# A four-layer transformer kernel: the last layer behind its self-attention as two threads of 128 tokens

### What is the reference?

```python
def layer3(x, c, context, ...):
    shift_a, scale_a, gate_a, shift_m, scale_m, gate_m = split(silu(c) @ W_mod + b_mod, 6)
    q, k, v = heads(modulate(ln(x), shift_a, scale_a) @ W_qkv + b_qkv)
    x = x + gate_a * (softmax(q @ k.T * scale) @ v @ W_proj + b_proj)      # self-attention, 512 keys
    q_c = heads(ln(x) @ W_qc + b_qc)
    k_c, v_c = heads(ln(context) @ W_kvc + b_kvc)                           # 77 context rows
    x = x + softmax(q_c @ k_c.T * scale) @ v_c @ W_cproj + b_cproj          # cross-attention
    h = gelu(modulate(ln(x), shift_m, scale_m) @ W_mlp1 + b_mlp1)           # 128 -> 512
    return x + gate_m * (h @ W_mlp2 + b_mlp2)
```

### Which lines change?

Behind the self-attention of layer 3 the 256 tokens are cut into two threads: g = 0 keeps the first tile of 128 tokens, and g = 1, whose own tokens are no longer needed, takes the second with half 1's buffers (`hT`, `U`, `HB`, `EX`, `PXT`), banks 2, 3, 4 and semaphores. Each thread has four units of cross-attention instead of eight, and a store of its own. The cross values, `up` and `out` matmuls load their weights once for each thread. In this part an `xturn` waits for the copy of the one before it (before: of the one two before), since each thread has a single bank for it. The `warm` steps change their bank: none are placed between the second thread's first `xturn` and the first thread's `up`. The costs by which the scheduler orders these steps are new.

```diff
+def units(l):
+    return 8 if l < 3 else 4
 def cross_steps(l, g):
     s = norm_steps(l, g, 1)
-    for u in range(8 + TURN_BEHIND):
+    behind = TURN_BEHIND if l < 3 else TURN_BEHIND - 1
+    for u in range(units(l) + behind):
...
     for l in range(1, NL):
         for g in range(G if l + 1 < NL else 1):
             attends += attend_steps(l, g)
+        for g in range(G):
             halves[g] += tail_steps(l, g)
...
-                    if u > (l == 3):
-                        need(("xturn", l, g, u), ("xturn", l, g, u - 1 - (l == 3)))
+                    if u:
+                        need(("xturn", l, g, u), ("xturn", l, g, u - 1))
             need(("out", l, g, 0), ("gates", l))
-            if l:
+            if l == 3 and g:
+                need(("rows_out", 3, 1, 0), ("rows_out", 3, 0, 0))
+            elif l:
...
                 bank = 0
+                if ("xturn", 3, 1, 0) in seen:
+                    bank = 5 if ("up", 3, 0, 2) in seen else None
...
+        def count(l, br=1):
+            return 1 if l == 3 and br else TG
+        def tokens(l, g, br=1):
+            a = g if count(l, br) == 1 else TG * g
+            return xs[:, a:a + count(l, br), :]
...
-            return (1, 2)[m % 2] if l == 3 else 1
+            return (1, 0)[g] if l == 3 else 1
...
-            def store():
-                sp.wait_ge(S["x", 0], 3 * NL)
-                sp.dma_start(out.rearrange("(t p) c -> p t c", p=P), xs[:, 0:TG, :]).then_inc(S["stored"], 16)
-                sp.wait_ge(S["stored"], 16)
+            def store(t):
+                sp.wait_ge(S["x", t], 3 * NL)
+                sp.dma_start(out.rearrange("(t p) c -> p t c", p=P)[:, t:t + 1, :], xs[:, t:t + 1, :]).then_inc(S["stored"], 16)
+                if t:
+                    sp.wait_ge(S["stored"], 32)
...
-                out_of(U[g][:, :, :].rearrange("p k n -> p (k n)"), PS[:, src, :], S["u", g])
+                if l == 3:
+                    rows_ = PS[:, src, :].rearrange("p (k n) -> p k n", k=2)
+                    out_of(U[g][:, :, 0:P], rows_[:, :, 0:P] if c or g == 0 else rows_[:, :, P:2 * P], S["u", g])
...
-                for t in range(TG):
+                for t in range(count(l)):
                     ins = mm(PS[:, bank, P * t:P * t + P], hT[g][:, P * t:P * t + P], wo)
...
-                    ins = mm(PS[32 * (hd % 4):32 * (hd % 4) + 32, bank, LG * half:LG * half + LG],
-                             VX[:, l % 2, 32 * hd:32 * hd + 32], r[:, hd, :], start=s == 0, stop=s == 1,
+                    ins = mm(PS[32 * (hd % 4):32 * (hd % 4) + 32, bank, LG * half:LG * half + n],
+                             VX[:, l % 2, 32 * hd:32 * hd + 32], r[:, hd, 0:n], start=s == 0, stop=s == 1,
```

More of the change, by code:

```diff
@@ L123 @@
            "texp": 9.0, "pick": 9.0, "xexp": 9.0, "tcopy": 9.0}
+LAST_COST = {("rows_out", False): [(AC, 0.4)], ("rows_turn", False): [(PE, 0.3)], ("over", False): [(DV, 0.55)],
+             ("over_turn", False): [(PE, 0.22), (AC, 0.28)], ("out", False): [(PE, 0.4)], ("add", False): [(DV, 0.3)]}
+LAST_COST.update({(name, True): stages for (name, _), stages in LAST_COST.items()})
+LAST_COST.update({("stats", True): [(DV, 0.6), (PL, 0.7)], ("norm", True): [(DV, 0.35)],
+                  ("turn", True): [(PE, 0.22), (AC, 0.38)]})
 def cost_of(step):
@@ L158, in cost_of @@
         c = [(PE, 1.0), (AC, 0.44)]
+    if len(step) > 3 and step[1] == 3 and (name, step[3]) != ("stats", 0) and (name, step[3] > 0) in LAST_COST:
+        c = LAST_COST[name, step[3] > 0]
     if name == "gate_rows" and step[1] < 3:
@@ L164, in cost_of @@
         c = [(PE, 0.93), c[1]]
+    if step[:2] == ("xvalues", 3):
+        c = [(PE, 1.2)]
+    if step[:2] == ("up", 3):
+        c = [(PE, 0.7), (AC, 0.35)] if step[-1] % 2 == 0 else [(AC, 0.35)]
+    if step[:2] == ("down", 3):
+        c = [(PE, 1.1)]
     if name == "values" and step[1] == 0:
@@ L275, in forward_steps @@
     return norm_steps(l, g, 2) + [("up", l, g, m) for m in range(4)] + [("down", l, g), ("add", l, g, 2)]
+def units(l):
+    return 8 if l < 3 else 4
 def cross_steps(l, g):
     s = norm_steps(l, g, 1)
-    for u in range(8 + TURN_BEHIND):
-        if u < 8:
+    behind = TURN_BEHIND if l < 3 else TURN_BEHIND - 1
+    for u in range(units(l) + behind):
+        if u < units(l):
             s.append(("xscores", l, g, u))
-        if u >= TURN_BEHIND:
-            s.append(("xturn", l, g, u - TURN_BEHIND))
+        if u >= behind:
+            s.append(("xturn", l, g, u - behind))
     return s + [("xvalues", l, g)]
@@ L290, in cross_sides @@
     s = [("tcopy", 0, g, u) for u in range(8)]
-    for l in range(1, NL if g == 0 else NL - 1):
-        for u in range(8):
+    for l in range(1, NL):
+        for u in range(units(l)):
             s += [("xsub", l, g, u), ("xexp", l, g, u)]
@@ L299, in tail_steps @@
     s = out_steps(l, g, 0) + cross_steps(l, g) + out_steps(l, g, 1) + forward_steps(l, g)
-    return s + (front_steps(l + 1, g) if l + 1 < NL else [("store",)])
+    return s + (front_steps(l + 1, g) if l + 1 < NL else [("store", g)])
 def maxima_steps(l, g, kh=None):
@@ L367, in all_steps @@
             maxima += maxima_steps(l, 1) + [("max_parts", l, 1, None), ("max_turn", l, 1, None)]
-    store = halves[0].pop()
+    stores = [h.pop() for h in halves]
     picks = topk_steps(0) + topk_steps(1)
@@ L421, in all_steps @@
     for l in range(NL):
-        for g in range(G if l + 1 < NL else 1):
+        for g in range(G):
             need(("xscores", l, g, 0), ("ctx_products", l, 3))
-            need(("xvalues", l, g), ("ctx_values", l), ("xturn", l, g, 7))
-            for u in range(8):
+            need(("xvalues", l, g), ("ctx_values", l), ("xturn", l, g, units(l) - 1))
+            for u in range(units(l)):
                 side = "xsub" if l else "tcopy"
@@ L474, in all_steps @@
         seen.add(step)
-    return with_tables(s + [store], idle)
+    return with_tables(s + stores, idle)
 def with_tables(steps, idle):
@@ L595, in build, with normed, stats_done @@
         BANK_P = (4, 2, 7, 7)
+        def count(l, br=1):
[3 more added lines that the diff above has]
+            return xs[:, a:a + count(l, br), :]
+        def normed(k):
+            return TG * k if k <= 10 else TG * 10 + k - 10
+        def stats_done(k):
+            return 5 * k if k <= 10 else 50 + 3 * (k - 10)
         def chain(l, g):
@@ L798, in stats @@
                 k = 3 * l + br
-                pool.wait_ge(S["ln", g], 5 * (k + 1))
-                g_.tensor_tensor(rstd[g][:, :], ve[g][:, :], mhalf[:, :], ALU.pow).then_inc(S["rs", g], 1)
+                n = count(l, br)
+                pool.wait_ge(S["ln", g], stats_done(k + 1))
+                g_.tensor_tensor(rstd[g][:, 0:n], ve[g][:, 0:n], mhalf[:, 0:n], ALU.pow).then_inc(S["rs", g], 1)
             def bias_rows_():
@@ L810, in bias @@
             def bias(l, g, c):
-                pool.wait_ge(S["xn", g], TG * (3 * l + c + 1))
+                pool.wait_ge(S["xn", g], normed(3 * l + c + 1))
                 if l == 1:
@@ L816, in bias @@
                     pool.wait_ge(S["bias_made"], (1, None, 2, 3)[l])
-                xh = xs[:, TG * g:TG * g + TG, :]
-                g_.tensor_tensor(xh, xh, BR[:, BIAS_AT[l, c], :].unsqueeze(1).broadcast_to([P, TG, C]),
+                xh = tokens(l, g, c)
+                g_.tensor_tensor(xh, xh, BR[:, BIAS_AT[l, c], :].unsqueeze(1).broadcast_to([P, count(l, c), C]),
                                  ALU.add).then_inc(S["xb", g], 1)
@@ L917, in turn @@
                     act.wait_ge(S["mod_in"], {0: 2, 1: 6, 3: 12, 6: 24}[k])
-                out_of(hT[g][:, :], PS[:, turn_bank(l, g, br), 0:LG], S["h", g], vec(l, br, 1), vec(l, br, 0))
+                n = P * count(l, br)
+                out_of(hT[g][:, 0:n], PS[:, turn_bank(l, g, br), 0:n], S["h", g], vec(l, br, 1), vec(l, br, 0))
             def project(l, g):
@@ L967, in rows_out @@
                 elif l:
-                    act.wait_ge(S["b_pv"], (unit_b(l, g) + 32) // 2)
+                    act.wait_ge(S["b_pv"], (unit_b(l, 0 if l == 3 else g) + 32) // 2)
                 else:
                     act.wait_ge(S["wv", g], 1)
-                out_of(U[g][:, :, :].rearrange("p k n -> p (k n)"), PS[:, src, :], S["u", g])
+                if l == 3:
+                    rows_ = PS[:, src, :].rearrange("p (k n) -> p k n", k=2)
+                    out_of(U[g][:, :, 0:P], rows_[:, :, 0:P] if c or g == 0 else rows_[:, :, P:2 * P], S["u", g])
+                else:
+                    out_of(U[g][:, :, :].rearrange("p k n -> p (k n)"), PS[:, src, :], S["u", g])
             def over_turn(l, g, c):
                 act.wait_ge(S["onT", g], 2 * l + c + 1)
-                out_of(hT[g][:, :], PS[:, out_banks(l, g, c)[2], 0:LG], S["oT", g])
+                n = P * count(l)
+                out_of(hT[g][:, 0:n], PS[:, out_banks(l, g, c)[2], 0:n], S["oT", g])
             def tcopy(l, g, u):
@@ L1014, in up @@
```

(51 more changed lines are left out.)

### Where does the old version spend its time?

How to read it: one execution, slowest core, us unless ns; L and a number is a source line. 1 busy time by engine, 2 the same in 40 slices (tenths; PEclk the granted TensorE clock), 3 DMA queues, 4 the chain that set the end, 5 groups by cost and what they waited for, 6 DMA issues and landing times.

```text
span 572.7 us, 9133 instructions; the slowest of 8 cores (563.4 to 572.7 us)
## 1 busy us (share of the span) xinstructions
PE 471.5 (82%) x3412; PEld 231.1 (40%) x3413; DVE 332.0 (58%) x1135; ACT 248.0 (43%) x529; POOL 67.5 (12%) x85
## 2 busy tenths in 40 slices
PE   6998767857877798899997777895999877888885
PEld 2456355445643122223455433131345554322343
DVE  4445779895468847602774598591047547840441
ACT  3252546644313033466544422455664443247132
POOL 3140232441100000000001200010000010000000
PEclk9558959967889559999999987787699999669799
DMA  8810000000000002000000000200000000000000
GB/s 222 233 54 3 2 1 1 2 1 1 2 0 2 1 1 92 3 2 1 1 1 1 2 0 2 94 1 3 1 1 1 1 1 1 0 4 1 0 1 9
DMA packets 3807, 10.73 MB, mean 19 GB/s; under 512 B 1143, under 2 KB 2228, under 8 KB 3252
## 3 DMA queue, kind: packets, MB, share of 16 engines
q1 hardware_dynamic: 3620, 9.90, 5.9%
q10 hardware_dynamic: 144, 0.26, 0.1%
HBM read 9.87 MB, written 0.13 MB: 17 GB/s over the span
## 4 chain that ended last, share of the span: by engine, by line
PE 33%; issue 22%; DVE 17%; ACT 4%; POOL 2%; SPq 1%; DMA 1%; ACTq 0%; POOLq 0%; DVEq 0%
PE PS L1067 27%; PE PS L1328 2%; DVE minus_max L1822 2%; POOL rstd L800 1%; DVE minus_max_first_keys L1827 1%; DVE hidden L1638 1%; DMA q_stacked<-max_rows 1%; DVE k_stacked L1676 1%; DVE stats L1628 1%; SPq L736 1%; PE PS L1278 1%; DVE minus_max L1827 1%; PE PS L1164 1%; ACT room L1032 1%; DVE x_state L1723 1%
## 5 line engine op out<-in xcount | busy, mean ns | idle before, releaser
L1032 ACT ACTIVATE room<-PS 128x512 f32<-128x512 f32 x160 | 86.8, 595 | 70.3 <-PE PS L1067 68.0
L1067 PE MATMUL PS<-k_stacked,q_stacked 64*64 64x64 bf16 (+2 forms) x352 | 65.6, 322 | 15.9 <-DVE minus_max L1817 3.8
L1067 PE MATMUL PS<-room,values 128*32 128x256 f32 (+1 forms) x896 | 62.4, 374 | 4.5 <-issue 2.2
L1067 PE MATMUL PS<-ones_bf 128*128 128x512 bf16 x146 | 45.7, 411 | 4.0 <-DVE vectors L1520 3.0
L800 POOL TENSOR_TENSOR rstd<-ve,minus_half 128x2 f32<-128x2 f32 x22 | 15.8, 719 | 280.5 <-DVE ve L1633 280.5
L1817 DVE CUSTOM_DVE_ANT_0 biased_scores<-PS,self_bias 128x512 bf16<-128x512 f32 x64 | 40.2, 688 | 13.8 <-PE PS L1067 13.8
L1067 PE MATMUL PS<-ctx_products,h_channels 128*128 128x308 f32 x112 | 44.2, 479 | 2.2 <-ACT h_channels L859 1.8
L1067 PE MATMUL PS<-hidden,select 64*128 64x256 bf16 x384 | 37.8, 320 | 9.7 <-DVE k_stacked L1676 4.2
L1067 PE MATMUL PS<-q_stacked,k_stacked 64*128 64x256 bf16 x320 | 36.7, 307 | 8.9 <-ACT room L1032 5.3
L1067 PEld LDWEIGHTS PS<-k_stacked,q_stacked 64*128 64x128 bf16 (+1 forms) x352 | 17.6, 110 | 62.3 <-DVE minus_max L1817 19.3
L859 ACT ACTIVATE room<-PS 77x512 f32<-77x512 f32 (+1 forms) x40 | 23.3, 589 | 34.6 <-PE PS L1328 21.5
(11 more groups left out here) (172 smaller groups left out, 776.6 us busy)
## 6 DMA issues: line engine op xcount, KB each, us to landing
weights<-in_weights SPq DMA_DIRECT2D x3, 1280.0 KB, 7.3
weights<-in_weights SPq DMA_DIRECT2D x1, 1088.0 KB
cross_probs<-in_ada_cols SPq DMA_DIRECT2D x1, 896.0 KB, 15.8
room<-in_ada_gates SPq DMA_DIRECT2D x1, 704.0 KB, 11.2
room_layer<-in_gate_rows SPq DMA_DIRECT2D x1, 704.0 KB, 13.5
out_bias<-in_bias_rows SPq DMA_DIRECT2D x1, 640.0 KB, 17.5
rope<-in_rope SPq DMA_DIRECT2D x1, 512.0 KB, 20.3
q_stacked<-max_rows SPq DMA_DIRECT2D x20, 6.0 KB
```

What stands on the lines that cost most here:

```text
L1032: a_.activation(GP[:, n % 3, i, :], PS[:, BANK_B[g][(2 * grp + i) % 3], :], ACT.Exp).then_inc(S["b_exp"], 1)
L1067: return t_.matmul(o, a, m, start=start, stop=stop, **kw)
```

### How long did it take before?

| | before |
|---|---|
| time, median of 3 runs | 571.18 us (568.4 to 578.87) |
| profiled execution: time | 574.55 us |
| profiled execution: span of its slowest core | 572.7 us (cores: 563.4 to 572.7) |
| mean granted TensorE clock of that core | 0.848 |
| busy, share of the span: TensorE / VectorE / ScalarE / GpSimd | 82% / 58% / 43% / 12% |
| end of the last self-attention product | 528.1 us |

### What happened to the run time?

Faster: a run takes 1.5% less time than it did.

| | before | after |
|---|---|---|
| time, median of 20 runs each | 575.44 us (568.4 to 581.47) | 565.44 us (560.25 to 568.35) |
| ratio after to before, 95% interval | | 0.9849 [0.9822, 0.9876] |
| profiled execution: time | 574.55 us | 563.54 us |
| profiled execution: span of its slowest core | 572.7 us | 561.8 us |
| from the first copy of attention rows to the end of the span | 44.55 us | 35.77 us |

The account below looks back on a forecast made before the run. It took the tail as bound by a relay between engines around 20.5 us of cross-attention with TensorE at half clock. Savings of 2.7 + 2.7 + 2.2 = 7.6 us from 571.2 gave 563.6 us, range 558 to 569.

Parts of the forecast that it names:

- The relay ahead of the scores: Layer 3's tail, ahead of the first cross scores: 7.9 us becomes 5.2 with halved columns, saving 2.7 us.
- The factor: In the relay stretches: halved columns scale time by 0.63, as one ScalarE copy; GpSimd's power and the store excepted.
- The cross-attention: The 20.5 us in the middle of the tail: no gain expected, TensorE doing both threads' work at half clock as before.
- waits that the other thread hides: In the middle of the tail: a gain there too, counted only in the range's fast end, 558 us.
- The relay and the forward part behind it: Behind the last cross scores, to the end: 8.0 us becomes 5.3 and 8.1 becomes 5.9, saving 2.7 + 2.2 us.
- The idea that the first thread's output and forward steps fill the gaps: In the 20.5 us of cross-attention: these steps take the idle time and the fillers' place; no gain expected there.
- The way to slower: Last three stretches: fewer fillers keep the clock low, some 12 us of work doubles, about 575 us; over 2% slower: 0.02.

### Why the prediction had the total and missed two of its three terms

The main cause of the gain is the two threads themselves: the steps on each thread's path are shorter, and the other thread's steps run beside them. With fillers (matmuls of ones that nobody reads, put where TensorE waits) that keep TensorE at its full clock throughout, the tail (here from the first copy of attention rows behind the self-attention of layer 3 to the issue of the first store) takes 37.68 us with one thread of 256 tokens and 30.90 us with two of 128: 6.8 us. The second cause is where the clock is low. The kernel before lost 42.27 - 37.68 = 4.6 us to half clock in its cross-attention, the kernel after loses 32.91 - 30.90 = 2.0 us, nearly all of it in its forward part (the `up` and `down` matmuls): 2.6 us net. Together they are the 9.4 us from 42.27 to 32.91. Of these 0.6 us go back behind the first store's issue: the second thread's addition and store end 2.86 us behind it, where the single store took 2.28. That leaves the 8.8 us of the profiles, next to 1.5% (8.7 us) in the runs.

These sizes rest on the traces. The whole times point the same way (0.9921 [0.9870, 0.9971] of the kernel before for one thread at full clock, 0.9804 [0.9714, 0.9893] for two), but their intervals touch. The single bank of each thread for its transposes and the scheduler's new costs are part of the two-thread kernel in every run, and what they do by themselves was not tried.

- The prediction said 563.6 us, 1.3% less, by 7.6 us in three terms: 2.7 us in the relay of steps ahead of the first cross scores, where the work passes from engine to engine; nothing in the 20.5 us of cross-attention; and 2.7 + 2.2 us in the relay and the forward part behind it, to the end. Measured: 7.87 to 5.93 us, 20.62 to 13.83, and 16.06 to 16.01 (cut at the first thread's copy of cross values), that is 1.9, 6.8 and 0.05 us. The total came out by luck, because two misses cancel.
- **The relay ahead of the scores** shrank as said, for the reason said. The factor was too hopeful: 5.93 of 7.87 us is 0.75, where the prediction took 0.63, that of one ScalarE copy, for all but the power on GpSimd. Other instructions lose less when their columns are halved (the scaled copy of `h_channels` 0.56 to 0.46 us, VectorE's addition 0.42 to 0.29). The power on GpSimd, for which no gain was forecast, went from 0.70 to 0.56 us.
- **The cross-attention** is the step that failed first: it was to run "at half clock as before" and gain nothing. The clock did not fall there. In the kernel before it falls 1.46 us behind 1.43 us of idle TensorE time; two threads leave only 0.97 us idle there. Cause and effect were tried from both sides: with that idle time filled, the one-thread kernel's cross-attention went from 20.62 to 16.03 us; with the fillers ahead of it taken out, the two-thread kernel's went from 13.83 to 19.33 us. So 4.6 of the 6.8 us are the clock. Of the other 2.2 us (16.04 to 13.83 at full clock), 0.9 is that the first thread need not wait for the second one's cross values, which are copied 0.89 us later. The rest, some 1.3 us, we read as waits that the other thread hides: near its end the one-thread cross-attention has TensorE wait for exponentials of ScalarE (0.38 and 0.60 us), with fillers in between. No run separates this. The prediction had put it only into its range.
- **The relay and the forward part behind it** failed next: 4.9 us were forecast, next to none came. At the full clock two threads save 7.87 + 5.89 - 6.45 - 4.69 = 2.6 us there. Half clock takes 2.0 of them back, the second thread's end 0.6. That the 2.6 us are less than 4.9 is the factor again: the relay came to 0.82 and the forward part to 0.80 of its length, not to 0.63. A reason can be read from the order, though no run prices it: the two threads run in step, so that both forward parts come together at the end of TensorE's order (the 16 `up` matmuls in turns, then the 16 `down`), and the first thread's end waits for `up` work of the second. The idea that the first thread's output and forward steps fill the gaps of the second one's cross-attention did not happen. An order in which the first thread leads was not tried. Up to 0.4 of the 2.6 us may not be the threads' doing: with one thread two fillers stand between the first and the second half of the `up` matmuls (from 565.54 to 565.97 us in the kernel before) while ScalarE waits for the latter, and the two-thread kernel has none there.
- **The way to slower** named the right danger, a low clock with fewer fillers near the end, but priced it as if it lasted through the second half of the cross-attention and all that follows: 12 us. It lasted 6.8 us and cost 2.0, and on two of the eight cores it lasted 3.4 us and cost 0.8 to 0.9.

The Trainium skill, "TensorE: Matmul & The Clock Gate", section "What's actually happening", says of this clock that "the default state is throttled, and activity releases the throttle". The runs agree in the direction: filling idle time kept the clock at 1.00, taking fillers out let it fall. On the way back the measurement is what counts: the kernel before stayed at 0.50 for 10.2 us, though the profile has TensorE busy all that time.

### What carries over to other kernels?

Before summing a change by busy times, look at the granted clock of each stretch, and ask what the change does to TensorE's idle time just ahead of it: a restructuring that shortens one wait can move a half-clock stretch from one part to another. Here the old place cost 4.6 us and the new one 2.0. When both causes act together, fix the clock in both kernels with fillers in idle time and compare the structures at equal clock. And when threads are split to overlap, look at whether the order lets one lead: here two threads in step saved 2.6 us behind the cross-attention at full clock, where 4.9 had been forecast; whether a leading thread saves more is open.

### What did the runs show of the hardware?

- The idle time of TensorE alone does not tell whether the clock falls. In the kernel before, TensorE is idle for 1.44 and 1.43 us ahead of the transposes at the two norms of the tail; behind the first the clock fell, behind the second it stayed at 1.00. With the first one filled, the same second one was followed by a fall (0.78 in the forward part).

```profile
534.98 0.44 PE L1164 MATMUL PS<-ident_select_base,hidden 128*128 128x128 f32 x2 [1.44 <-DVE hidden L1638]
...
563.47 0.44 PE L1164 MATMUL PS<-ident_select_base,hidden 128*128 128x128 f32 x2 [1.43 <-DVE hidden L1638]
```

- A half-clock stretch lasted 10.2 us in the kernel before and 6.8 us in the kernel after (3.4 us on two of its cores). TensorE was busy in all of the first and in 5.97 of 6.84 us of the second.
- Ahead of the tail, where the program is the same on all cores and in both kernels, cores of one execution differ a good deal: in the kernel after the self-attention ends between 516.3 and 526.0 us. This spread is as large as the whole gain, and it is the part behind it, alike on nearly all cores, that could be compared to a tenth of a us.
